# A graph layer's edge loop: the first projection ahead of the first half of the sums on TensorE, and the copy of that half behind the squares on ScalarE

## What was changed

On TensorE the call of the first half of the sums, `sums(c - 10, i, loop, 0)`, moves behind the projection `y` of group c - 1. On ScalarE the copy of that half, `copy_sums(c - 10, i, loop, 0)`, moves behind the squares of the scaled values (`e_z`) and of the projection (`e_ysq`). All instructions, their sizes and their waits stay as they are.

```diff
@@ TensorE, body @@
                     last.then_inc(s_tr, 1)
-                sums(c - 10, i, loop, 0)
                 x = c - 1
                 if is_group(x, loop):
                     n = UNROLL * i + x
@@ @@
                     if loop or x >= 1:
                         pe.wait_ge(s_ysq, n)
                     project(x, i, 0, y_ps, s_y)
+                sums(c - 10, i, loop, 0)
                 x = c - 10
                 if is_batch_end(x, loop):
@@ ScalarE, body @@
                     nc.scalar.activation(eat[:, c % 4, :], eat_ps, ACT.Copy).then_inc(s_eat, 1)
-                copy_sums(c - 10, i, loop, 0)
                 x = c - 5
                 if is_group(x, loop):
                     n, k = UNROLL * i + x, x % PR
@@ @@
                     if loop or x >= 2:
                         act.wait_ge(s_yv, n - 1)
                     nc.scalar.activation(ysq[:, x % 2, :, :].rearrange("p (b t) c -> p b (t c)", b=2), y_ps, ACT.Square).then_inc(s_ysq, 1)
+                copy_sums(c - 10, i, loop, 0)
                 x = c - 3
                 if is_group(x, loop):
```

## The computation

```python
ke = layer_norm(einsum('ef,hfd->hed', x_edge, Wke)); ve = layer_norm(einsum('ef,hfd->hed', x_edge, Wve))
rel_k = layer_norm(concatenate([ke, k[:, src]], -1) @ relk_W + relk_b)
qk = sum(q[:, dst] * rel_k, -1) / 4.0
lse = log(segment_sum(exp(qk - m[dst]), dst)) + m
rel_v = layer_norm(concatenate([ve, v[:, src]], -1) @ relv_W + relv_b)
agg = segment_sum((qk - lse[dst]) * rel_v, dst)
x = layernorm(x + layer_norm(relu(agg @ z_W + z_b)))
```

## Baseline

| | before |
|---|---|
| median of 3 runs | 3045.44 us (3043.52 to 3045.7) |
| profiled execution, its own time | 3046.67 us |
| its span in the profile | 3044.9 us |
| VectorE (DVE) busy | 2908.2 us, 96% |
| TensorE (PE) busy | 2833.6 us, 93% |
| GpSimd (POOL) busy | 2416.0 us, 79% |
| ScalarE (ACT) busy | 2306.9 us, 76% |
| TensorE's weight loads (PEld) busy | 2518.2 us, 83% |
| granted TensorE clock, mean | 0.97 of full |

### Profiler output for the unedited kernel

One profiled execution on the slowest core, in us unless ns is written; L12 is line 12 of the kernel. 1 busy time (PEld: TensorE's weight loads), 2 busy tenths in 40 slices (PEclk: granted clock), 3 DMA queues, 4 the chain that ended last, 5 costly groups with the idle time before them and its releaser, 6 DMA issues. The chain is left out here.

```text
span 3044.9 us, 75878 instructions
## 1 busy us (share of the span) xinstructions
PE 2833.6 (93%) x18674; PEld 2518.2 (83%) x18870; DVE 2908.2 (96%) x3387; ACT 2306.9 (76%) x5276; POOL 2416.0 (79%) x2622
## 2 busy tenths in 40 slices
PE   4659999999999999999999999999999999996945
PEld 3349999999999999999999999999999999994633
DVE  7879999999999999999999999999999999996957
ACT  2448888888888888888888888888888888884536
POOL 7768888888888888888888888888888888883773
PEclk8879999999999999999999999999999999999967
DMA  3468888888888888888888888888888888886642
GB/s 88 148 184 243 258 255 257 256 256 257 253 258 254 257 258 255 255 257 255 258 256 253 257 255 257 256 255 257 255 255 256 255 258 253 258 258 193 156 120 77
DMA packets 660921, 715.95 MB, mean 235 GB/s; under 512 B 97993, under 2 KB 554430, under 8 KB 660469
## 3 DMA queue, kind: packets, MB, share of 16 engines
q1 hardware_dynamic: 568201, 499.33, 51.9%
q0 software_dynamic: 84896, 211.42, 26.5%
q10 hardware_dynamic: 7756, 4.43, 0.6%
HBM read 482.62 MB, written 231.46 MB: 235 GB/s over the span
## 5 line engine op out<-in xcount | busy, mean ns | idle before, releaser
L1301 POOL DMA_INDIRECT e_rows<-node_table,e_gcol x1564 | 1932.9, 1236 | 423.2 <-issue 306.6
L1123 PE MATMUL banks<-w_edge,e_eat 128*128 128x240 f32 x6256 | 1396.6, 367 | 0.7 <-ACT e_ysq L1230 0.6
L1123 PEld LDWEIGHTS banks<-w_edge,e_eat 128*128 128x128 f32 x6256 | 1190.0, 190 | 88.1 <-issue 1.1
L1116 PE MATMUL banks<-e_h,e_oh 128*128 128x248 f32 x3128 | 805.8, 380 | 9.5 <-ACT e_agg L1200 5.3
L1411 DVE TENSOR_REDUCE e_zs<-e_z 128x96 f32<-128x1440 f32 x391 | 641.4, 1640 | 0.2
L1116 PEld LDWEIGHTS banks<-e_h,e_oh 128*128 128x128 f32 x3128 | 534.0, 191 | 43.9 <-DVE e_h L1416 7.0
L1200 ACT ACTIVATE e_agg<-banks 128x496 f32<-128x496 f32 x782 | 453.8, 580 | 96.2 <-PE banks L1116 95.2
L1209 ACT ACTIVATE e_oht<-banks 128x512 bf16<-128x512 f32 x391 | 233.4, 597 | 313.4 <-PE banks L1136 156.5
L1399 DVE TENSOR_TENSOR e_p<-banks,e_yr 128x960 f32<-128x960 f32 x391 | 449.2, 1149 | 4.8 <-PE banks L1123 3.5
L1416 DVE TENSOR_TENSOR e_h<-e_p,e_zw 128x960 f32<-128x960 f32 x391 | 448.2, 1146 | 1.2 <-POOL e_zw L1314 1.2
L1379 DVE TENSOR_TENSOR e_p<-e_p,e_rows 128x960 f32<-128x960 f32 x391 | 449.3, 1149 | 0.0
(11 more groups left out here) (413 smaller groups left out, 2591.8 us busy)
## 6 DMA issues: line engine op xcount, KB each, us to landing
tile_sums<-e_agg SPq DMA_DIRECT2D x391, 496.0 KB
e_q<-q_by_rank SPq DMA_DIRECT2D x1564, 96.0 KB
e_ea<-in_edge_attr SPq DMA_DIRECT2D x390, 256.0 KB
e_rows<-node_table,e_gcol POOLq DMA_INDIRECT x1564
edge_lse<-t_lse_sb SPq DMA_DIRECT2D x14, 448.0 KB, 3.5
edge_qk<-e_qkt SPq DMA_DIRECT2D x130, 48.0 KB
node_table<-n_tb SPq DMA_DIRECT2D x24, 240.0 KB, 2.7
n_x<-in_x SPq DMA_DIRECT2D x24, 128.0 KB, 2.3
```

Of the source, the lines that this page charges most:

```text
L1116: last = nc.tensor.matmul(agg_ps[:, (j % 2) * AW:(j % 2 + 1) * AW], oh[:, x % OR, j, :], hh[:, x % HR, j, :, :].rearrange("p h e -> p (h e ...
L1123: last = nc.tensor.matmul(out_ps[:, j // 2, (j % 2) * 2 * HC:(j % 2 + 1) * 2 * HC], eat[:, x % 4, j * P:(j + 1) * P], t["w_edge"][:, at:at ...
L1301: g.indirect_dma_start(out=rows[:, k, j, :], out_offset=None, in_=table, in_offset=bass.IndirectOffsetOnAxis(ap=gcol[:, kb, at:at + 1].bit ...
```

## On the chip

The kernel needs nearly the same time, 0.41% more.

With the change the kernel takes 3059.24 us (median of 9 runs, 3055.02 to 3067.69), against 3047.15 us for the kernel before, now with ten runs (3043.52 to 3049.76). The ratio is 1.0041, with a 95% interval of 1.0031 to 1.0051: slower by some 12 us.

The account below looks back on a forecast made before the run. It took VectorE and TensorE as both practically full, with VectorE's pace giving 3045 us. Stalls of 0.033 us x 391 = 13 us were to come on top; it forecast 3056 us, range 3042 to 3080.

Parts of the forecast that it names:

- No gain in the loop: Loop over 391 groups: the projection's square starts earlier, but its reader VectorE never waited, so no gain.
- The margin: Second half of the sums, waiting for the first half's copy: 1.68 us of room becomes a 0.02 to 0.1 us stall.
- 0.033 us a turn: Loop: a stall of 0.05 us in two of three turns, times 391 groups, costs 13 us.
- Its own sum: Whole kernel: 3045 us at unchanged pace plus 13 us of stalls in the loop; the forecast given was 3056 us.
- the two outcomes that it thought likely: Whole kernel: slower by over 0.2%, chance 0.51, or within 0.2%, chance 0.42.
- ScalarE's new order: ScalarE in the loop: copy after both squares ends at about 1508.55-1508.6, against a weight load wanted at 1508.53.
- both engines practically full: Loop: VectorE 500.00 us busy in 500, TensorE 497.98; neither has room to give back.
- The other side: ScalarE's hand-overs overlap about 0.1 us, so the copy lands in time; VectorE sets 3045 us; within 0.2% had 0.42.

## Afterwards

### Why the prediction was right

**The cause.** The loop is paced by TensorE, and the change makes its second half of the sums wait for ScalarE's copy of the first half, 0.02 to 0.10 us in two of three turns. TensorE's mean turn is 6.583 us instead of 6.554, and 0.029 x 391 = 11 us of the measured 12. With the second half moved behind the second projection, so that this one wait has room, the kernel took 3046.01 us, ratio 0.9995 (0.9986 to 1.0004), while both moved blocks stood where the change puts them. With a small extra instruction on ScalarE that puts off the copy by 0.14 us it took 3099.01 us; with the same instruction behind the copy, 3057.45 us, nothing more than the change alone.

**No gain in the loop.** The prediction said that an earlier square of the projection brings nothing, since its reader never waited. Right: with the wait given room, and the square early, the time is that of before and not below.

**The margin.** It said that the copy would fall from 1.68 us ahead of need to a stall of 0.02 to 0.1 us, and counted with 0.05 us in two of three turns. The trace after has 0.02 us in five turns of twelve, 0.08 in one, 0.10 in two, none in the four that have the extra transpose, which the prediction had named as those that escape. Its 0.033 us a turn was measured as 0.029 by the mean turn, and 0.032 by these stalls.

The place and the size are right, but that they met so closely is partly luck, in two ways. It added ScalarE's records at full length, though they overlap by some 0.1 us, and so had the copy end 0.02 to 0.07 us after the load wants to start; in the common turns the copy ends 0.03 us before that, and the 0.05 us from the end of a copy to the load, for which the prediction had no figure, make the stall of 0.02. And most of the loss, 0.27 of the 0.38 us, comes from three turns in twelve in which ScalarE starts late, which it did not foresee. Its own sum gives 3045 + 13 = 3058 us; for the 2 us less of its 3056 it gives no reason. Of the two outcomes that it thought likely, the one that came (slower by over 0.2%) had 0.51, no change 0.42.

**Where it looked.** It put the whole cost on ScalarE's new order. With the copy of the first half moved ahead of the square of the projection again, the kernel still took 3053.03 us, ratio 1.0017 (1.0008 to 1.0026): half of the loss or more stays (7 us of 12, 0.020 us a turn of 0.029). That share comes from TensorE's exchange, after which the first half ends so late that even a copy which follows it at once has no room for a late start. With TensorE's part of the change alone, the second half waits in the same three turns of twelve.

**Who pays.** It called both engines practically full, with little slack on TensorE. The traces sharpen that. In the kernel before, VectorE's turn of seven instructions took 6.541 us from 1000 to 1600 us, TensorE's 6.554, both without a stop. TensorE enters the loop ahead: at 257 us VectorE's longest reduction (L1411) started 4.40 us behind the start of the TensorE turn that was under way, at 1000 us 2.9 to 3.0, at 2000 us 1.7 to 1.75. While this lead is spent, VectorE looks like the limit (500.00 us busy of 500); once it is down, VectorE waits now and then and shows 499.63. But as TensorE never stops, the time of the loop is its turn times their number. In the changed kernel the lead starts at 3.34 us and is down to 1.54 us by about 600 us, stays between that and 1.7, and VectorE shows 499.04. So an engine with 100% busy time was not the one that set the end.

**The other side.** The prediction's way to no change was that the hand-overs of ScalarE overlap by 0.1 us, so that the copy lands in time. They do overlap, and in the common turns the copy did end 0.03 us before the load was due; but the 0.05 us from the one to the other are more than that. ScalarE's part alone, with TensorE's order of before, cost 316 us (3363.19 us), and TensorE's part alone 22 us (3068.06 us), one execution each. Together they cost 12: TensorE's part takes back nearly all that ScalarE's part costs, ScalarE's part about half of what TensorE's costs, and what is left is the last few hundredths.

### What to carry to other kernels

When a block moves, follow the bank that it shares: here two halves of a sum use one bank, and the later the first half and its copy are, the less room the second has before it must wait. Work out the new margin from start-to-start steps, not from record lengths, and take off what the release costs (0.05 us here) and how late single starts come (up to 0.09 us here, in some turns of every pass): a margin smaller than these together is paid for in part of the turns. Look for the pacing engine by the mean time of its turn and by what happens to the distance between two engines over the whole loop; busy shares of 100% can belong to an engine that is only catching up.

### What the runs showed of the hardware that was not expected

In four of each twelve turns, one pass of the hardware loop, the changed kernel's ScalarE starts an instruction 0.05 to 0.09 us later than in the others: 0.50 us instead of 0.41 from the matmul L1136 to ScalarE's `e_oht` in one of them (1050.76 to 1051.26, against 1511.57 to 1511.98), at the square of the projection in another, at the copy in the other two. The pattern recurs at the same places of every pass. One of the four is a turn with the extra transpose, whose room hides it; the other three carry 0.27 us of the 0.38 us of stalls in twelve turns, and with the copy between the squares they carry all of it. The kernel before had such late starts too, in four of twelve turns, with 1.68 us of room to hide them. What makes them late no run here shows.

VectorE's records overlap: the seven of a turn add up to 7.13 us (means of 1000 to 2000 us in the kernel before), and a turn takes 6.541 us, so each hides about 0.08 us of its neighbour.
